# A written-out attention program with three operand buffers, and the split of the maxima moved to VectorE

### Which function is being tuned?

```python
xn = layernorm(x)                          # x: 4 x 1024 x 128, float32
qkv = einsum('bhce,ef->bhcf', heads(xn), Wqkv) + bqkv   # 16 heads of 8
att = einsum('bhqe,bhke->bhqk', q, k) / sqrt(8)
att = softmax(att * tril(ones, k=-1))      # masked scores are 0, not minus infinity
s = (att @ v, heads joined) @ Wr + br
g = silu(fp8(xn) @ weight_fp8.T + bias)
out = x + s * g
```

### What was edited?

The operand buffers become three. The two loads of a step are issued at units 2 and 31 of the step two ahead of it, where they stood at units 27 and 38. All eight pairs are written out, and each bank and ring slot is numbered through the whole program. Gate, values and numerators keep two batches in place of four; for later pieces ScalarE sets the count column anew. The store of a finished piece gets a place of its own, 6 units behind the addition. The split of the maxima goes from GpSimd (five operations) to VectorE (four), without the change of sign, which now sits in the constant of the key operand.

```diff
+KEPT = 2 * CB
+HELD = KEPT // PB
+OPS = 3
...
-def slot_before(n, slots, units):
-
-    return (n - slots) % units, int(n < slots)
+def buffer(n, t, slots, units):
+
+    return (units * t + n) % slots
+
+
+def slot_before(n, t, slots, units):
+
+    return divmod(units * t + n - slots, units)
...
            "fill suf": NAU + 18, "read suf": NAU + 19, "fill ffn": NAU + 20, "read ffn": NAU + 21,
-           "gate": NAU + 24, "keep v": NAU + 5, "tanh": NAU + 23}
+           "gate": NAU + 28, "keep v": NAU + 5, "tanh": NAU + 23}
 FINISH = {"divide": NAU + 5, "times": NAU + 17, "fill ot": NAU + 23, "read ot": NAU + 24, "fill y": NAU + 26,
-          "read y": NAU + 27, "add": NAU + 27}
+          "read y": NAU + 27, "add": NAU + 27, "store": NAU + 33}
 AT = {"max 0": 1, "fill out 0": 6, "read out 0": 7, "fill rows 0": 9, "read rows 0": 10, "v": 23,
       "fill rows 1": 29, "read rows 1": 30, "fill out 1": 32, "read out 1": 33, "weight 0": 7, "weight 1": 34,
-      "parts 0": 1, "parts 1": 26}
+      "load 1": 2, "load 0": 31}
...
-            if n == AT[f"parts {half}"]:
-                order.append((half, "PARTS", half))
...
-        if n == AHALF1:
-            order.append((2, "LOAD", 1))
-        if n == NAU - 1:
-            order.append((2, "LOAD", 0))
+        for half in range(2):
+            if n == AT[f"load {half}"]:
+                order.append((2, "LOAD", half))
...
+        gate = sb("gate", [P, KEPT, D])
+        v_all = sb("v_all", [P, KEPT, H, VC])
+        num = sb("num", [P, KEPT, H, VC])
+        q_op = sb("q_op", [P, OPS, G, C], BF16)
+        k_op = sb("k_op", [P, OPS, G, C], BF16)
...
-            for u in range(AHEAD):
-                pair(u)
-            with engine.Fori(AHEAD, PAIRS - AHEAD) as u:
-                pair(u)
-            for u in range(PAIRS - AHEAD, PAIRS):
+            for u in range(PAIRS):
                 pair(u)
...
             def load_operands(half, u, par):
 
-                if later(u):
-                    wait_apart(sp, S["split_stored"], SPLIT * (AHEAD + pieces_for(u)))
-
-                    t = 2 * (u - 1) + par
-                    wait_apart(sp, S["st_full"], NAU * t + (AHALF1 if half else NAU))
-                    wait_apart(sp, S["s_full"], NSU * (t + 1))
+                t = 2 * u + par
+                if t == 2:
+                    sp.wait_ge(S["rows_set"], 4)
+                if t > 1:
+                    pieces = 2 * step_batch(u) + (1 if half else 2)
+                    sp.wait_ge(S["split_stored"], SPLIT * (AHEAD + pieces))
+                if t > 2:
+                    sp.wait_ge(S["st_full"], NAU * (t - 2))
+                    sp.wait_ge(S["s_full"], NSU * (t - 2))
                 tok, head = C * step_batch(u) + PT * half, step_head(u, par)
-                done = S[f"upper_loaded{par}"] if half else S[f"lower_loaded{par}"]
+                done = S[f"upper_loaded{t % OPS}"] if half else S[f"lower_loaded{t % OPS}"]
                 for side, op in enumerate((q_op, k_op)):
                     rows = split_dram[side, bass.ds(head, G), :, :, :, bass.ds(tok, PT)]
-                    sp.dma_start(op[0:ROWS, par, :, half * PT:(half + 1) * PT],
+                    sp.dma_start(op[0:ROWS, t % OPS, :, half * PT:(half + 1) * PT],
                                  rows.rearrange("h f a b t -> (f a b) h t")).then_inc(done, 16)
 
-            def load_rows(par, half, t):
+            def load_rows(half, t):
 
                 sp.wait_ge(S["rows_copied"], 2 * t + (1 if half else 2))
-                sp.dma_start(q_op[MROW:MROW + NP3, par, :, half * PT:(half + 1) * PT], top_t[:, half, :])\
+                sp.dma_start(q_op[MROW:MROW + NP3, t % OPS, :, half * PT:(half + 1) * PT], top_t[:, half, :])\
                     .then_inc(S["rows_loaded"], 16)
...
-                elif what == "FINISH" and of[0] == "add":
+                elif what == "FINISH" and of[0] == "store":
...
+                    if later(p, HELD):
+                        act.wait_ge(S["v_op_ready"], 2 * p - 4)
+                    act.activation(v_all[:, bass.ds(kept_block(p), PB), :, 0:HE],
                                    v_p[:, :, :].rearrange("p n (h e) -> p n h e", e=HE), ACT.Copy)\
                         .then_inc(S["v_copied"], 1)
                 elif stage == "read suf":
                     act.wait_ge(S["suf_full"], p + 1)
-                    act.activation(num[:, bass.ds(piece_block(p), PB), :, 0:HE],
+                    if later(p, HELD):
+                        act.wait_ge(S["o_done"], p - HELD + 1)
+                        act.activation(num[:, bass.ds(kept_block(p), PB), :, HE],
+                                       count[:, bass.ds(4 * (1 - p % 2), PB)].rearrange("p (n a) -> p n a", a=1)
+                                       .to_broadcast([P, PB, H]), ACT.Copy).then_inc(S["count_set"], 1)
...
-                m, back = slot_before(n, STBANKS, NAU)
-                if later(t, back):
-                    pe.wait_ge(S["exp_done"], NAU * (t - back) + m + 1)
+                before, m = slot_before(n, t, STBANKS, NAU)
+                if before >= 0:
+                    pe.wait_ge(S["exp_done"], NAU * before + m + 1)
                 if n == 0 or AU[n - 1][0] != half:
                     pe.wait_ge(S["rows_loaded"], 32 * t + (16 if half else 32))
                 for c, h in enumerate(heads):
-                    mm = pe.matmul(st_ps[:, n % STBANKS, c * nq:(c + 1) * nq],
-                                   k_op[:, par, h, P * kb:P * (kb + 1)], q_op[:, par, h, q0:q0 + nq],
+                    mm = pe.matmul(st_ps[:, buffer(n, t, STBANKS, NAU), c * nq:(c + 1) * nq],
+                                   k_op[:, t % OPS, h, P * kb:P * (kb + 1)], q_op[:, t % OPS, h, q0:q0 + nq],
...
-                    dve.wait_ge(S["low_ready"], n - 2)
+                    dve.wait_ge(S["rows_full"], n - 2)
+                hi, mid, low = (top_p[:, half, :, c, :] for c in range(NP3))
                 dve.tensor_reduce(top[:, half, :, :], tops[:, half, :, :, :], AX.X, ALU.max)\
                     .then_inc(S["top_ready"], 1)
+                dve.tensor_reduce(hi, tops[:, half, :, :, :], AX.X, ALU.max).then_inc(S["hi_ready"], 1)
+                dve.wait_ge(S["top_ready"], n)
+                dve.wait_ge(S["hi_ready"], n)
+                dve.tensor_tensor(top_r[:, half, :, :], top[:, half, :, :], hi, ALU.subtract)\
+                    .then_inc(S["res_ready"], 1)
+                dve.tensor_tensor(mid, top[:, half, :, :], hi, ALU.subtract).then_inc(S["mid_ready"], 1)
+                dve.wait_ge(S["res_ready"], n)
+                dve.wait_ge(S["mid_ready"], n)
+                dve.tensor_tensor(low, top_r[:, half, :, :], mid, ALU.subtract).then_inc(S["low_ready"], 1)
...
-            pool.memset(q_op[64:128, :, :, :].bitcast(F32), 0.0).then_inc(S["rows_set"], 1)
-            pool.wait_ge(S["rows_set"], 1)
-            pool.memset(k_op[64:128, :, :, :].bitcast(F32), 0.0).then_inc(S["rows_set"], 1)
-            pool.wait_ge(S["rows_set"], 2)
-            pool.memset(k_op[MROW:MROW + NP3, :, :, :].bitcast(F32), TWO_ONES).then_inc(S["rows_set"], 1)
-            pool.wait_ge(S["rows_set"], 3)
+            def set_rows(first, end):
+
+                mine = slice(first, end)
+                pool.memset(q_op[64:128, mine, :, :].bitcast(F32), 0.0).then_inc(S["rows_set"], 1)
+                pool.memset(k_op[64:128, mine, :, :].bitcast(F32), 0.0).then_inc(S["zeros_set"], 1)
+                pool.wait_ge(S["zeros_set"], 1 if first == 0 else 2)
+                pool.memset(k_op[MROW:MROW + NP3, mine, :, :].bitcast(F32), TWO_MINUS).then_inc(S["rows_set"], 1)
+                pool.wait_ge(S["rows_set"], 2 if first == 0 else 4)
+
+            set_rows(0, 2)
...
-            def max_parts(half, t):
-
-                n = 2 * t + (1 if half else 2)
-                hi, mid, low = (top_p[:, half, :, c, :] for c in range(NP3))
-                if later(t):
-                    pool.wait_ge(S["rows_full"], n - 2)
-                wait_apart(pool, S["top_ready"], n)
-                pool.tensor_scalar(top_n[:, half, :, :], top[:, half, :, :], -1.0, None, ALU.mult)\
-                    .then_inc(S["negated"], 1)
-                pool.tensor_scalar(hi, top[:, half, :, :], -1.0, None, ALU.mult).then_inc(S["hi_ready"], 1)
-                pool.wait_ge(S["negated"], n)
-                pool.wait_ge(S["hi_ready"], n)
-                pool.tensor_tensor(mid, top_n[:, half, :, :], hi, ALU.subtract).then_inc(S["mid_ready"], 1)
-                pool.tensor_tensor(top_r[:, half, :, :], top_n[:, half, :, :], hi, ALU.subtract)\
-                    .then_inc(S["res_ready"], 1)
-                pool.wait_ge(S["mid_ready"], n)
-                pool.wait_ge(S["res_ready"], n)
-                pool.tensor_tensor(low, top_r[:, half, :, :], mid, ALU.subtract).then_inc(S["low_ready"], 1)
...
+                elif what == "SETUP" and of[0] == "rows":
+                    pool.wait_ge(S["qk_low"], 2 * AHEAD)
```

(87 more changed lines are left out.)

### What did one profiled run look like?

How to read it: one execution, slowest core, us unless ns; L and a number is a source line. 1 busy time by engine, 2 the same in 40 slices (tenths; PEclk the granted TensorE clock), 3 DMA queues, 4 the chain that set the end, 5 groups by cost and what they waited for, 6 DMA issues and landing times.

```text
span 609.6 us, 14922 instructions
## 1 busy us (share of the span) xinstructions
PE 526.4 (86%) x4003; PEld 245.9 (40%) x4065; DVE 478.9 (79%) x856; ACT 455.6 (75%) x949; POOL 332.4 (55%) x692
## 2 busy tenths in 40 slices
PE   0437689999999998988989898998989899989994
PEld 0124343544354434444344343444344434443432
DVE  6579888889889788976889678878889697879513
ACT  0324279888988898776987788877987788787882
POOL 5422449545763676473863658454853646463641
PEclk9957589999999999997999899999999999999998
DMA  5068104211330215021420306002430302030001
GB/s 140 9 182 253 44 3 155 80 41 43 136 100 20 63 65 172 4 60 36 152 82 1 95 1 207 26 17 78 147 86 1 97 2 80 3 97 2 2 5 49
DMA packets 50862, 43.24 MB, mean 71 GB/s; under 512 B 4864, under 2 KB 50816, under 8 KB 50816
## 3 DMA queue, kind: packets, MB, share of 16 engines
q1 hardware_dynamic: 47600, 42.36, 23.2%
q10 hardware_dynamic: 3216, 0.33, 0.4%
HBM read 21.31 MB, written 20.97 MB: 69 GB/s over the span
## 4 chain that ended last, share of the span: by engine, by line
PE 57%; DVE 9%; issue 9%; ACT 7%; DMA 6%; POOL 6%; ACTq 3%; SPq 2%; POOLq 0%; DVEq 0%; another core or an unknown queue 0%
PE pv_ps L822 16%; PE s_ps L789 15%; PE st_ps L803 15%; DVE tops L1019 4%; DMA q_op<-top_t 4%; ACT probs L653 3%; PE mix_ps L719 3%; PE mix_ps L768 3%; PE mix_ps L731 2%; DMA split_dram<-qk_p 1%; ACTq L697 1%; ACTq L702 1%; DVE tops L1028 1%; ACT diag L628 1%; SPq L528 1%
## 5 line engine op out<-in xcount | busy, mean ns | idle before, releaser
L653 ACT ACTIVATE probs<-st_ps 128x512 f32<-128x512 f32 (+2 forms) x624 | 321.8, 569 | 87.1 <-PE st_ps L803 54.7
L1019 DVE TENSOR_REDUCE tops<-s_ps 128x1 f32<-128x512 f32 (+4 forms) x496 | 296.0, 633 | 67.7 <-PE s_ps L789 62.6
L789 PE MATMUL s_ps<-k_op,q_op 96*128 96x128 bf16 (+3 forms) x1152 | 233.9, 282 | 28.2 <-DVE tops L1019 14.7
L803 PE MATMUL st_ps<-q_op,k_op 128*128 128x512 bf16 (+3 forms) x706 | 204.7, 326 | 1.3 <-ACT probs L653 0.6
L1188 POOL TENSOR_SCALAR_AFFINE_SELECT probs<-probs 128x128 f32<-128x128 f32 (+2 forms) x368 | 124.5, 351 | 121.3 <-ACT probs L653 118.1
L822 PE MATMUL pv_ps<-probs,v_op 128*32 128x512 f32 (+3 forms) x1536 | 164.7, 501 | 0.9 <-POOL probs L1188 0.5
L803 PEld LDWEIGHTS st_ps<-q_op,k_op 128*128 128x128 bf16 x768 | 68.3, 98 | 150.2 <-ACT probs L653 101.4
L789 PEld LDWEIGHTS s_ps<-k_op,q_op 96*128 96x128 bf16 x1152 | 100.3, 100 | 63.1 <-DVE tops L1019 24.4
L628 ACT ACTIVATE diag<-s_ps 128x512 f32<-128x512 f32 x128 | 76.7, 599 | 15.1 <-PE s_ps L789 15.1
L1146 POOL TENSOR_SCALAR_AFFINE_SELECT diag<-diag 128x1024 f32<-128x1024 f32 x64 | 70.3, 1098 | 32.2 <-ACT diag L628 30.5
L1028 DVE TENSOR_REDUCE tops<-diag 128x8 f32<-128x1024 f32 x64 | 77.5, 1211 | 5.9 <-POOL diag L1146 5.4
(11 more groups left out here) (113 smaller groups left out, 424.7 us busy)
## 6 DMA issues: line engine op xcount, KB each, us to landing
split_dram<-qk_p SPq DMA_DIRECT2D x36, 384.0 KB, 3.4
q_op<-split_dram SPq DMA_DIRECT2D x32, 288.0 KB
k_op<-split_dram SPq DMA_DIRECT2D x32, 288.0 KB
x_all<-L_attn_x SPq DMA_DIRECT2D x4, 512.0 KB, 8.4
out<-y SPq DMA_DIRECT2D x8, 256.0 KB, 2.4
split_dram<-qk_p SPq DMA_DIRECT2D x6, 288.0 KB, 4.2
split_dram<-probs SPq DMA_DIRECT2D x6, 288.0 KB, 4.0
split_dram<-qk_p SPq DMA_DIRECT2D x6, 96.0 KB, 2.2
```

Of the source, the lines that this page charges most:

```text
L653: act.activation(probs[:, n % RING, 0:w], st_ps[:, n % STBANKS, 0:w], ACT.Exp, scale=SCALE)\
L789: mm = pe.matmul(s_ps[:, n % SBANKS, c * w:(c + 1) * w], q_op[0:MROW, par, h, P * i:P * (i + 1)], k_op[0:MROW, par, h, P * k0:P * (k0 + nk ...
L803: mm = pe.matmul(st_ps[:, n % STBANKS, c * nq:(c + 1) * nq], k_op[:, par, h, P * kb:P * (kb + 1)], q_op[:, par, h, q0:q0 + nq], start=True ...
L1019: dve.tensor_reduce(tops[:, half, i % 4, heads[0]:heads[-1] + 1, slot], s_ps[:, n % SBANKS, 0:len(heads) * nk * P].rearrange("p (h k) -> p ...
```

### How fast was the old version?

| | us |
|---|---|
| median of 3 runs | 605.58 (602.27 to 608.27) |
| span of the profiled execution | 609.6 |
| TensorE busy | 526.4 (86%) |
| VectorE busy | 478.9 (79%) |
| ScalarE busy | 455.6 (75%) |
| GpSimd busy | 332.4 (55%) |

### What was expected?

The prediction took TensorE as the engine on which the end hangs, waiting for rows of maxima at step boundaries. 605.6 - 11 (buffers) - 3 (loop written out) + 6 (split) = 597.6; forecast 597 us, 583 to 608.

### Did it help?

New time over old: 1.0066, so slower.

| | before | after |
|---|---|---|
| median, us | 606.02 (602.27 to 613.08, 20 runs) | 610.99 (609.11 to 614.19, 20 runs) |
| ratio after to before | | 1.0066 (95% interval 1.0046 to 1.0086) |
| VectorE busy, us | 478.9 | 509.5 |
| GpSimd busy, us | 332.4 | 301.7 |

The account below looks back on a forecast made before the run.

Parts of the forecast that it names:

- the queue's order: At the loop's step boundaries: operand loads issued ahead of the copied rows of maxima make TensorE wait, 11.9 us in 7 waits.
- about 11 of these 11.9 us: TensorE's waits for rows at step boundaries in the loop's four pairs: a third buffer gives about 11 us back.
- 3 from writing out the loop: The loop's four pairs: writing them out removes register arithmetic and three jumps, an estimated 3 us.
- VectorE's split costs about 6 us of its 29: Split of the maxima: four more VectorE operations in 32 sets, 0.9 us each, 29 us in all, 6 counted.
- the share of a fifth: Part of VectorE's added 29 us counted in the time, 6 us, as VectorE waits 34.2 us for scores in the loop.
- The sum: Whole kernel: 605.6 - 11 - 3 + 6 = 597.6 us, said as 597 for the same stall in the written-out pairs.
- The strongest way to a loss: VectorE's splits fall where score banks are full; nearly all 29 us reach TensorE, about 620 us; slower by over 1%: 0.16.

### Why was the prediction wrong?

The kernel went from 606.0 to 611.0 us because the change held a gain of about 10 us and three of its parts gave back more. With the pairs written out alone, the kernel took 600.1 us; with three buffers as well, but without the three costly parts, 595.8. The changed kernel took 611.0, so 15.2 us were given back. Undone one at a time from the changed kernel, these parts were worth: the move of the gate 5.7 us (605.3), the split on VectorE 5.7 (605.3), the zeroing of the third buffer in the setup 2.6 (608.35). That makes 14.0; the 1.2 us left were not isolated. Each figure is good to about 1 us: by the ratios to the kernel before measured beside them, the three are 4.9, 5.9 and 2.8.

Point by point:

- **That the queue's order made the rows late, and that a third buffer cures it: right as to the cause.** In the changed kernel the rows are issued 0.02 us after their copy, at 302.93 against 302.91, and no wait of TensorE between 207 and 485 us is put down to them. Before, operand loads were issued ahead of them, and the waits of the weight loads that are put down to them were 11.9 us there.
- **That about 11 of these 11.9 us come back by the buffers and 3 from writing out the loop: mis-sized.** At the eight step boundaries of that stretch the first weight load that needs new rows waited 13.0 us in all before, 10.0 with the pairs written out and 5.0 with three buffers as well. Even rows that come early leave 0.62 us at each boundary, so only what stood above that was to be won, and the prediction took nearly all of each wait as gain. It also took the wait of a weight load for TensorE's: where the weight load waited 1.54 us, the products stood still 1.07. In time, writing out alone gave 5.4 us (by its ratio of 0.9911; the 3 us were read from no row) and the buffers 4.3 on top; by the ratio of 0.9826 both together gave 10.6 (6.7 to 14.4), in place of 14. What writing out gains beside the 3 us of waits stays open.
- **That VectorE's split costs about 6 us of its 29: right in size, though the share of a fifth was chosen and not worked out.** With the split put back on GpSimd the changed kernel took 5.7 us less, and VectorE was busy 488.7 us in place of 509.5. With two buffers the split cost only 3.3. There a step inside a pair took 30.7 us with the split against 30.6 without it, since the rows were late anyway; with three buffers it is 30.8 against 29.6. So in these steps the split takes back what the buffers gain.
- **The sum left two costs out, and this is the step that failed.** It took the smaller buffers, the moved stages and the third buffer's fill for free. Gate, values and numerators keep two batches in the changed kernel, to make room. The new gate is then written only when the old piece has been multiplied, so its product, 1.27 us on GpSimd, went from unit 24 of a step to unit 28, between the masks. A mask of the diagonal is what VectorE's next reduction waits for: 2.08 us, and 0.76 with the gate back, in four pairs. The four waits are 5.3 us shorter in all with the gate back, and the four steps in which they stand 1.14 us each (three of 37.8 us become 36.6, one of 32.6 becomes 31.4), 4.6 of the 5.7 us. VectorE's own step for the gate was moved with it, beside GpSimd's product of the finished piece, and took 1.51 us where it took 0.42. The room was not even needed for the gate: the kernel with the gate back has three operand buffers too.
- **The zeroing of the third buffer** went into the setup at 34.21 us, where GpSimd was idle but VectorE made statistics. A VectorE operation of 0.18 us then took 1.52, one of 0.19 took 1.31, and the first reduction of scores came 2.56 us later. Put at 46.4 to 51.8 us, where VectorE has mostly reductions to do, it cost nothing that could be seen (three reductions beside it took 1.88 us, as without it), and the kernel took 2.6 us less.

With these two, and with each term as measured, the sum is 606.0 - 10.6 + 5.7 + 5.7 + 2.6 = 609.4, and 611.0 was measured. Of the 13.4 us by which the forecast sum of 597.6 missed, the two costs left out are 8.3 and the gain put too high 3.4; 1.6 us stay open. The strongest way to a loss that was named, nearly all of VectorE's 29 us on the path, did not happen.

That VectorE's operations grew longer beside GpSimd's agrees with the Trainium skill, SBUF — State Buffer, section "Who interferes with whom": one pair of ports is shared by VectorE and GpSimd, an instruction of VectorE in a two-port mode takes it whole, and whichever comes second is blocked to the end of the first. The trace agrees for VectorE's step for the gate: it starts 0.06 us behind a GpSimd product of 1.28 us and takes 1.51 in place of 0.42.

### What carries over to other kernels?

A buffer more is paid for where the room comes from. Ask first whether the room is needed at all; here the gate could stay whole. Then list every stage that moves because a smaller buffer is free later, and read from the timeline what stands next to its new place, above all on an engine that also does short work on the chain. An engine's idle time is no free place for a fill if its neighbour works on the critical path then and is slowed by it, as VectorE's 0.18 us became 1.52 here. A wait in a profile is not all gain: here 0.62 us of each stayed when the rows came early. And two changes that draw on the same slack don't add: the split cost 3.3 us with two buffers and 5.7 with three.

### What did the runs show of the hardware?

- The profile counts the time that VectorE is held up beside GpSimd as busy. VectorE's step for the gate (the tile `th`) took 7.7 us over its eight times in the kernel after and 3.3 before, with the same shapes. Of the 30.6 us that VectorE was busy longer, the four new operations are only 22.8 (6.1 + 5.6 + 5.5 + 5.6).
- A fill on GpSimd of 3 partitions took as long as one of 64, 1.80 us for 2,048 float32 elements each:

```profile
34.21 1.80 POOL L1138 MEMSET q_op<- 64x2048 f32 x1
...
37.84 1.80 POOL L1141 MEMSET k_op<- 3x2048 f32 x1
```

- With four of the eight pairs in a hardware loop the kernel was slower by 5.4 us than with all pairs written out, though the written-out kernel loads more instructions (0.34 MB in the instruction queue before, 0.54 written out). Not all of that need be the loop itself. In the traced execution of the kernel before, the granted clock was 0.5, the lower of TensorE's two levels (1.2 GHz), from 274.6 to 281.5 us and from 346.3 to 349.7, and both falls came while TensorE stood still ahead of products with new rows (for 2.46 and 0.71 us). Three steps of the loop took 41.4, 38.7 and 37.3 us there; the same steps written out took 37.0, 36.4 and 36.4. No other trace shows such a fall between 85 and 580 us.
- At the very end TensorE has only short products with waits between. Its granted clock was 0.51 from 598.5 us on in the kernel after, and 0.82 from 600 us on in the kernel before; in the ten us ahead of that it had been busy 7.85 and 7.97 us. The last eight products with `wr_sb` took 2.05 us in the kernel after and 1.13 in the one that is only written out. From GpSimd's last copy of the values to the end it is 50.9 us in the kernel after, and 49.1 both with the gate back and with the zeroing set later, where the clock stayed at the upper level (2.4 GHz) to the last 1.3 us. So up to 1.7 us of what these two traces gain over the changed kernel's lies here. The clock fell early as well with the split alone put back on GpSimd (over the last 12.2 us) and with all three costs taken out (over the last 11.5), and the runs don't show why it does so in these three kernels and not in the others.
